# ScalarE takes three batches' statistics and two more key copies, and the hand-over between the first and the second attention is reordered

**Profile.** How to read it: one execution, slowest core, us unless ns; L and a number is a source line. 1 busy time by engine, 2 the same in 40 slices (tenths; PEclk the granted TensorE clock), 3 DMA queues, 4 the chain that set the end, 5 groups by cost and what they waited for, 6 DMA issues and landing times.

```text
span 235.9 us, 4638 instructions; the slowest of 8 cores (231.3 to 235.9 us)
## 1 busy us (share of the span) xinstructions
PE 215.2 (91%) x1704; PEld 146.1 (62%) x1704; DVE 144.8 (61%) x335; ACT 117.0 (50%) x196; POOL 106.9 (45%) x159
## 2 busy tenths in 40 slices
PE   6899689899999999998779789999999999989995
PEld 6775465554544654446757576757767667655885
DVE  2797959996987787412554534656548474625561
ACT  2226232485765756867158424545355553545061
POOL 8672655999920003900431008174371825532062
PEclk9999979999999999999999958999999999999999
DMA  6999401010011000000000000244262533510001
GB/s 129 269 257 289 152 1 46 3 33 11 4 43 37 3 0 0 3 0 3 1 0 0 3 0 3 11 34 33 14 43 13 40 20 29 33 15 0 3 0 47
DMA packets 9607, 9.57 MB, mean 41 GB/s; under 512 B 1328, under 2 KB 7472, under 8 KB 9456
## 3 DMA queue, kind: packets, MB, share of 16 engines
q1 hardware_dynamic: 9584, 9.27, 22.2%
HBM read 6.31 MB, written 0.26 MB: 28 GB/s over the span
## 4 chain that ended last, share of the span: by engine, by line
PE 46%; issue 16%; POOL 15%; SPq 8%; DVE 8%; DMA 4%; ACT 2%; POOLq 0%
PE bank L755 7%; PE bank L720 6%; PE bank L764 6%; POOL a_probs L596 6%; POOL a_probs L588 5%; DMA b_q<-b_k 4%; POOL a_probs L580 3%; PE bank L949 3%; PE bank L841 2%; SPq L428 2%; PE bank L726 1%; PE bank L985 1%; SPq L390 1%; PE bank L777 1%; PE bank L708 1%
## 5 line engine op out<-in xcount | busy, mean ns | idle before, releaser
L1368 DVE TENSOR_REDUCE a_neg_max<-bank 128x1 f32<-128x512 f32 x64 | 41.9, 683 | 10.1 <-PE bank L720 9.8
L1159 ACT ACTIVATE a_probs<-bank 128x512 f32<-128x512 f32 x64 | 36.3, 600 | 18.3 <-PE bank L755 17.3
L1224 ACT ACTIVATE a_probs<-bank 128x1024 f32<-128x1024 f32 (+1 forms) x24 | 22.1, 951 | 25.3 <-PE bank L949 24.6
L580 POOL TENSOR_SCALAR_AFFINE_SELECT a_probs<-a_probs 128x256 f32<-128x256 f32 (+1 forms) x24 | 11.3, 487 | 50.7 <-ACT a_probs L1224 50.7
L553 POOL TENSOR_TENSOR f_rstd<-f_var,minus_half 128x2 f32<-128x2 f32 x8 | 5.5, 707 | 48.0 <-DVE f_var L1415 48.0
L1489 DVE TENSOR_REDUCE a_neg_max<-bank 128x2 f32<-128x768 f32 (+1 forms) x16 | 17.4, 1091 | 9.5 <-PE bank L917 9.5
L960 PE MATMUL bank<-a_probs,x_all 128*64 128x512 f32 (+3 forms) x128 | 20.8, 445 | 0.0
L726 PE MATMUL bank<-a_select 128*128 128x256 f32 x126 | 20.2, 291 | 0.0
L726 PEld LDWEIGHTS bank<-a_select 128*128 128x128 f32 x126 | 18.3, 194 | 2.7 <-ACT a_select L1240 0.8
L764 PE MATMUL bank<-a_probs,a_v_stack 128*32 128x512 f32 x128 | 17.9, 604 | 0.7 <-ACT a_probs L1159 0.7
L449 POOL TENSOR_TENSOR a_rstd<-a_ve,minus_half 128x4 f32<-128x4 f32 x8 | 8.5, 1067 | 14.2 <-DVE a_ve L1319 14.1
(11 more groups left out here) (199 smaller groups left out, 516.7 us busy)
## 6 DMA issues: line engine op xcount, KB each, us to landing
x_all<-in_x_all SPq DMA_DIRECT2D x3, 512.0 KB, 8.8
a_probs<-b_recip_den SPq DMA_DIRECT2D x48, 32.0 KB, 3.4
b_raw<-in_wqk_b SPq DMA_DIRECT2D x1, 1024.0 KB, 15.1
wide_consts<-in_wide SPq DMA_DIRECT2D x1, 704.0 KB, 11.8
x_all<-in_x_all SPq DMA_DIRECT2D x2, 256.0 KB, 3.7
fc_q<-in_fc_q SPq DMA_DIRECT2D x2, 256.0 KB, 12.3
b_raw<-in_wv_b SPq DMA_DIRECT2D x1, 512.0 KB, 11.4
b_wo<-in_wo SPq DMA_DIRECT2D x1, 512.0 KB, 12.1
```

The source lines that it names most:

```text
L580: last = nc.gpsimd.affine_select(out=to, in_=to, compare_op=ALU.is_ge, fill=0.0, base=0, pattern=[[0, 4 // len(blocks)], [1, P]], channel_ ...
L1159: nc.scalar.activation(PR[kt][:, p, :], score_bank(n)[:], ACT.Exp, scale=SCALE_A).then_inc(exp_done, 1)
L1224: nc.scalar.activation(to, src, ACT.Exp, scale=SCALE_B).then_inc(b_exp, 1)
L1368: nc.vector.tensor_reduce(NMW[g % 2][:, qt, 32 * p:32 * p + 1], pM[n % 3][:], AX.X, ALU.max, negate=True)\
```

**Old kernel.**

| what | value |
|---|---|
| time, median of 3 runs | 236.48 us (235.21 to 237.24) |
| the profiled execution | 237.64 us |
| its span, slowest core (core 0) | 235.9 us |
| spans of cores 1 to 7 | 231.9, 234.6, 231.7, 232.9, 231.3, 232.3, 231.8 us |
| granted clock, cores 0 and 2 / the others | 0.978 / 0.993 |
| PE / DVE / ACT / POOL busy on core 0 | 91% / 61% / 50% / 45% |

**Computes.**

```python
x = x + attn_a(layernorm(x))     # 16 heads of 8; rotary; the attention runs over the batch of 8:
                                 # qkv = x @ qkv_w.T + b ; softmax(q k^T * scale) v ; @ proj_w.T + proj_b
x = x + ffn(layernorm(x))        # ffn(x): h = layernorm(x)*gamma + beta
                                 #   z = silu(h @ dequant(fc1) + b1) @ dequant(fc2) + b2 ; x + 0.5*z
x = x + attn_b(layernorm(x))     # 16 heads of 64, causal; sum over heads of softmax(masked) v @ Wo + bo
x = x + ffn(layernorm(x))        # the same ffn again

def _layernorm(x, axis=-1, eps=1e-05):
    m = jnp.mean(x, axis=axis, keepdims=True)
    v = jnp.var(x, axis=axis, keepdims=True)
    return (x - m) / jnp.sqrt(v + eps)
```

**Patch.**

- Mean and centred sum of squares of the last three batches (twelve 128x128 tiles) are taken by ScalarE with summed outputs, 24 instructions; VectorE loses those twelve `bn_stats` and three batches of aggregation. GpSimd gains three small scalings.
- All four key copies of group 0 are made by ScalarE; the two DMA copies go.
- The preparation of groups 1 to 3 moves by up to two steps; the output turning of groups 0 to 2 goes two steps later.
- The output rows of a group are normalized in one VectorE instruction on 128 partitions where there were four on 32, and turned by 16 small matmuls where there were 4 transposes (the projection's weight rows are permuted on the host's side of the layout to match).
- The eight matmuls of `sum_bias` move from steps 31 to 38 behind the last score unit, in place of filler matmuls.
- The Silu table is loaded at step 64; `fc2`, `turn_xt`, `x_final` and the statistics of the feed-forward are reordered; in the second attention's entry both head pairs 0 and 1 are projected ahead of the row maxima, and `max_banks` changes to allow it.

```diff
         RDA = sb("a_recip_den", [P, TT, GP], F32)
-        OX = sb("a_o_rows", [ROWS, GP, TOK, DA], F32)
+        ON = sb("a_o_rows", [P, GP, TT * DA], F32)
         OCT = sb("a_o_cols", [P, N], F32)
...
-        STEPS = {
-            "turn_x0": {2: -12, 3: 8}, "turn_x1": {2: -7, 3: 11},
-            "project": {1: -19, 2: -6, 3: 13},
-            "rotate": {1: -19, 2: -6, 3: 12},
-            "project_v": {0: -18, 1: -11, 2: -4, 3: 14},
-            "turn_v": {0: -13, 1: -8, 2: -2, 3: 15},
-            "values": {0: -13, 1: -6, 2: -2, 3: 14},
-            "select_q": {1: -16, 2: 0, 3: 17}, "select_k": {1: -12, 2: 4, 3: 20},
-        }
-        LAST_STATISTICS = -AHEAD
+        STEPS = {'turn_x0': {2: -10, 3: 8}, 'turn_x1': {2: -7, 3: 11}, 'project': {1: -18, 2: -5, 3: 13}, 'rotate': {1: -18, 2: -5, 3: 12}, 'project_v': {0: -18, 1: -13, 2: -2, 3: 14}, 'turn_v': {0: -15, 1: -9, 2: -2, 3: 15}, 'values': {0: -15, 1: -9, 2: -2, 3: 14}, 'select_q': {1: -14, 2: 0, 3: 17}, 'select_k': {1: -12, 2: 4, 3: 20}}
+        LAST_STATISTICS = -AHEAD + 2
         LATE_BATCHES = 3
...
         POOL_FROM = 3
-        FILL = {UNITS + 3: 6, UNITS + 5: 10, UNITS + 7: 6}
+        BIAS = {UNITS + 3: range(0, 3), UNITS + 5: range(3, NP)}
+        FILL = {UNITS + 7: 6}
         FFN_STEP = 41
...
+        def after_group(k, steps):
+
+            return at_step(k, (20 if k >= UNITS else 22) + steps)
+
         def score_bank(n):
...
-            return (bM, bL, bS)[part] if i == 0 else bM
+            return (bL, bS, bL)[part] if i == 0 else bM
...
                     sp.wait_ge(s_filled, GP * TT)
-                for p in range(GP) if g else (2, 3):
+                for p in range(GP):
                     rows = slice(32 * p, 32 * p + 32)
...
             sp.dma_start(WQK[:], d["wqk_b"]).then_inc(b_w_in, 16)
-            for g in range(NG):
+            for g in range(1, NG):
                 copy_pairs(g)
...
-                pool.wait_ge(a_var_done, b + 1)
+                if b < B - LATE_BATCHES:
+                    pool.wait_ge(a_var_done, b + 1)
+                else:
+                    late = b - (B - LATE_BATCHES)
+                    pool.wait_ge(a_square_by_act, TT * (late + 1))
+                    nc.gpsimd.tensor_scalar(a_ve[:, b], a_ve[:, b], 1.0 / D, EPS, ALU.mult, ALU.add).then_inc(a_var_by_pool, 1)
+                    pool.wait_ge(a_var_by_pool, late + 1)
                 nc.gpsimd.tensor_tensor(a_rstd[:, b], a_ve[:, b], MINUS_HALF[:, 0:TT], ALU.pow).then_inc(a_rstd_done, 1)
...
             def norm(u, batches=range(BPG)):
-                b = slice(u * BPG + batches[0], (u + 1) * BPG)
-                nc.gpsimd.tensor_scalar(a_neg_mean[:, b], a_mv[:, b, :, 0], -1.0, None, ALU.mult).then_inc(a_neg_done, 1)
-                pool.wait_ge(a_neg_done, u)
+                first_b, end = u * BPG + batches[0], min((u + 1) * BPG, B - LATE_BATCHES)
+                if first_b < end:
+                    b = slice(first_b, end)
+                    nc.gpsimd.tensor_scalar(a_neg_mean[:, b], a_mv[:, b, :, 0], -1.0, None, ALU.mult).then_inc(a_neg_done, 1)
+                    pool.wait_ge(a_neg_done, u)
                 pool.wait_ge(a_rstd_done, BPG * (u + 1))
...
                 pool.wait_ge(F.xn_ready, F.count(layer, c))
+                if (layer, c) == (0, 1):
+                    pool.wait_ge(F.ht_lo, F.count(layer, c))
                 nc.gpsimd.tensor_tensor(F.XR[c][:], F.XN[c][:], B2H[:].unsqueeze(1).broadcast_to([P, TU, P]), ALU.add)\
...
             roots(0, 1)
+            root3(0, 0)
             residual(0, 1)
-            root3(0, 0)
             bias_out(0, 0)
...
                 tokens = slice(qt * P, (qt + 1) * P)
-                if n < 2 * TT:
+                if g == 0:
                     pe.wait_ge(pair_copied, p + 1)
                 else:
-                    pe.wait_ge(pairs_in, 16 * (GP * (g + 1) - 2))
+                    pe.wait_ge(pairs_in, 16 * GP * g)
                 nc.tensor.matmul(pM[n % 3][:], QS[g][:, tokens], KP[g][p], start=True, stop=True).then_inc(max_filled, 1)
...
                     pe.wait_ge(exp_done, n - 3)
-                pe.wait_ge(pairs_in, 16 * (GP * (g + 1) - 2))
+                if g == 0:
+                    pe.wait_ge(pair_copied, GP)
+                else:
+                    pe.wait_ge(pairs_in, 16 * GP * g)
                 nc.tensor.matmul(score_bank(n)[:], KP[g][p][:, kt * P:(kt + 1) * P], QS[g], start=True, stop=True)\
...
                     at = (hl * BPG + bl) * ROWS
-                    last = nc.tensor.transpose(pX[:, at:at + ROWS], OX[:, p].rearrange("r j d -> r (j d)"),
-                                               IDENT[0:ROWS, 0:ROWS])
+                    for m in range(TT):
+                        rows = slice(m * ROWS, (m + 1) * ROWS)
+                        last = nc.tensor.matmul(pX[rows, at:at + ROWS], ON[rows, p, :], IDENT[rows, rows],
+                                                start=True, stop=True)
                 last.then_inc(oc_turned, 1)
...
                 if c == 0:
-                    pe.wait_ge(bias_total, 1)
+                    pe.wait_ge(stacked, 2 * NG)
                 else:
...
-            def fc2(layer, c):
+            def fc2(layer, c, parts=range(FT)):
                 to = F.out_banks[c]
-                for t in range(FT):
+                for t in parts:
                     pe.wait_ge(F.silu_done, F.count(layer, c, FT, t + 1))
...
                                                 start=(t == 0 and k == 0), stop=(t == FT - 1), skip_group_check=True)
-                last.then_inc(F.fc2_done, 1)
+                if FT - 1 in parts:
+                    last.then_inc(F.fc2_done, 1)
...
                 pe.wait_ge(b_w_in, 48)
-                pe.wait_ge(stacked, 2 * NG)
-                nc.tensor.matmul(bank[7][:, 0:P], BVW[:, j, :], WO[:, j, :], start=(j == 0), stop=(j == NP - 1))\
+                pe.wait_ge(exp_done, UNITS)
+                nc.tensor.matmul(pS[1][:, 0:P], BVW[:, j, :], WO[:, j, :], start=(j == 0), stop=(j == NP - 1))\
                     .then_inc(bias_sum, 1)
...
                 pe.wait_ge(wqk_ready, i // 2 + 1)
-                if i > 0:
-                    pe.wait_ge(sm_reduced, 1 if i == 1 else 3 * i)
+                if i == 1:
+                    pe.wait_ge(F.xt_lo, F.count(0, 1))
+                elif i > 1:
+                    pe.wait_ge(sm_reduced, 3 * i)
                 to = projected_b(i, qk)
...
                         pe.wait_ge(b_lo, 2 * i + 2)
+                    else:
+                        pe.wait_ge(F.v_copied, 2 * TU)
                 elif i == 0 and part == 1:
-                    pe.wait_ge(F.v_copied, 2 * TU)
+                    pe.wait_ge(b_lo, 2)
                 elif i == 0:
-                    pe.wait_ge(b_lo, 2)
+                    pe.wait_ge(sm_reduced, 1)
                 else:
...
                         pv(g, kt)
-                for half in range(2):
-                    if (g := at_step(k, 20 + half)) is not None:
+                if (g := after_group(k, 0)) is not None:
+                    for half in range(2):
                         turn_out(g, half)
-                if (g := at_step(k, 23)) is not None:
+                if (g := after_group(k, 3)) is not None:
                     turn_rows(g)
-                if 0 <= (j := k - (FFN_STEP - 10)) < NP:
-                    sum_bias(j)
+                if k in BIAS:
+                    for j in BIAS[k]:
+                        sum_bias(j)
                 if k in FILL:
-                    keep_busy(FILL[k], pS[1])
+                    keep_busy(FILL[k], pS[0])
                 if k == FFN_STEP + 2:
...
+            fc2(0, 0, range(0, 2))
             project_out(1)
-            fc2(0, 0)
+            fc2(0, 0, range(2, FT))
+            keep_busy(8, pS[0])
             turn_h(0, 1)
-            keep_busy(8, pS[1])
+            keep_busy(8, pS[0])
             for part in range(2):
...
                 fc1_lo(0, 1, part)
+            turn_xt(0, 0)
             fc2(0, 1)
-            turn_xt(0, 0)
             values(0, 0, 0)
+            values(0, 0, 1)
             turn_xt(0, 1)
-            values(0, 0, 1)
...
             pe.wait_ge(F.xt_hi, F.count(0, 1))
-            project_b(0, 0)
-            project_b(0, 1)
-            values(0, 1, 0)
             pe.wait_ge(masks_set, 9)
...
             pe.wait_ge(ones_set, 3)
-            for part in range(3):
-                smax_unit(0, part)
-            values(0, 1, 1)
+            project_b(0, 0)
+            project_b(0, 1)
             project_b(1, 0)
             project_b(1, 1)
+            smax_unit(0, 0)
+            smax_unit(0, 1)
+            values(0, 1, 0)
+            smax_unit(0, 2)
+            values(0, 1, 1)
             turn_max_b(0)
...
+            def mean_late(n):
+
+                b, t = B - LATE_BATCHES + n // TT, n % TT
+                act.wait_ge(xa_in[b], 16)
+                wait(act, a_mean_by_act, n - 3)
```

(65 more changed lines are left out.)

**Outcome.** New time over old: 0.9557, so faster.

| what | before | after |
|---|---|---|
| time, median | 236.86 us (4 runs, 235.21 to 237.65) | 225.99 us (4 runs, 225.76 to 226.45) |
| ratio | | 0.9557, 95% interval 0.9515 to 0.9599 |
| profiled execution | 237.64 us | 226.45 us |
| span of the slowest core | 235.9 us | 224.6 us |
| spans of the eight cores | 231.3 to 235.9 us | 223.0 to 224.6 us |

The change takes 10.9 us from the median. Two things differ at a glance: every core is faster, and the cores are alike.

The account below looks back on a forecast made before the run. The limit changes by stage, with TensorE full in the loop. From 235.9 us, 4.5 + 1.5 + 0.9 + 0.5 + 4.0 = 11.4 us, or 9.4 from 232, end near 224; with new waits 226.5 us, range 222.5 to 231.5.

Parts of the forecast that it names:

- Entry of the second attention: At the second attention's entry, projecting pair 1 first closes most of TensorE's 2.80 us gap: 2.5 us, plus 1.5 of clock.
- the loss at the entry: TensorE's 2.80 us idling for `low_b` of pair 1 and the next 4 us at clock 0.50, claimed on every core.
- Start: At the kernel's start, the DMA wait, the half clock and twelve VectorE statistics go: 4.5 us for core 0.
- the second figure: At the start, some 2.5 us counted for the other cores, which already have less of the DMA wait.
- the clock's share: At the start, the lower clock of 0.54 behind the DMA wait stretches about 1.7 us of work.
- a wait of one or two microseconds at step -10: At the start, delayed roots and GpSimd's normalization of group 2 hold step -10 back by one or two microseconds.
- the term that was too small: In the full TensorE loop, four bias matmul pieces of about 0.42 us move into filler slots: 1.5 us.
- the term that was too large: At the loop's end, one VectorE instruction for four saves about 0.9 of 1.18 us; the feed-forward's order perhaps 0.5.
- The feed-forward's order: Behind the loop, the feed-forward's new order saves perhaps 0.5 us.
- new waits: Over the whole kernel, new waits eat some of the gain, so the forecast is 226.5 us by the metric.

**Why the prediction was right in total, and where some of its terms were off.**

**The outcome.** Main cause: two waits of TensorE, and the half clock behind them, went away, and a full TensorE list in the loop became shorter. Of the 10.9 us (236.86 to 225.99) the largest part is the entry of the second attention. With that entry's old order alone put back into the changed kernel it took 230.30 us, 4.3 us more. The rest is the start (from the last early transposition to the first exponential), 4.3 us on the core that was slowest before and 1.2 on the median core, and the loop of the first attention, 2.9 us on an ordinary core and 3.5 on that slowest one.

**Entry of the second attention: right, and split too low on the clock.** The prediction said that VectorE's `low_b` of pair 1 stood behind three reductions, that TensorE idled 2.80 us for it and then ran at a clock of 0.50, and that projecting pair 1 first would give 2.5 us for the gap and 1.5 for the clock, 4.0 in all. The old order put back cost 4.3 us; with 22 filler matmuls in its gap, which kept the granted clock at 1.00 on all cores, it cost 2.0 us. So the order is worth 2.0 us and the clock 2.3 (2.0 by the means of the executions in place of the medians). The clock's part is larger because it runs on into the head pairs: the stretch behind the entry took up to 74.87 us with a fall and 73.7 without, on top of up to 1.3 us in the entry itself (14.11 against 12.82). One piece of the entry's gain was not isolated: cores that kept their clock took 13.31 us for it in the old kernel (with ScalarE's copies alone put in), and 12.8 in the new one with the old entry, so 0.5 us come from something else, and the feed-forward before it was reordered as well.

**Not every core falls, but one always did.** The prediction said that the loss at the entry was on every core. The wait was; the fall was not. With the old entry in the changed kernel all eight cores waited 2.80 us, two of them in the profiled execution kept a clock of 1.00 and took 12.8 us for the entry, the others up to 14.11. Why one core falls and another does not stays open. In 19 executions of the kernel before, the cores' mean clocks stand at 1.000, 0.993, 0.985 and 0.978, with median spans of 230.6, 231.8, 233.6 and 234.7 us (27, 76, 39 and 10 of 152 spans). The metric is the slowest of eight, so it reads the two lower groups nearly always. That is the main reason why the time fell by 10.9 us while the median core's span fell by 8.5.

**Start: right size on the slowest core, reason in two parts.** The prediction gave 4.5 us on core 0 for the DMA wait of 3.07 us, the half clock behind it and VectorE's statistics, and 2.5 us on the other cores. Core 0 gained 4.33 us; the other cores but one 0.8 to 1.5, so the second figure was too high. ScalarE's copies alone, put into the kernel before in place of the two on the DMA queue, made the start 20.8 us on every core (it had been 20.8 to 24.6) and took 1.7 us off the time: the wait on the DMA and its clock were the whole excess of the slow cores. Most of that excess is the clock: before, five cores waited 0.45 to 1.74 us for the DMA, kept a clock of 1.00 and took at most 21.45 us for the start, while cores 0 and 2 waited 3.07 and 2.23 us, fell to 0.50 and took 24.3 and 24.6. (The prediction put the clock's share at about 1.7 us, from 3.70 us at a mean of 0.54.) Putting the DMA copies back into the changed kernel cost only 0.5 us and no fall of the clock: the waits there were at most 1.44 us. With the DMA copies and VectorE's statistics both put back two cores in eight fell, one of them behind a wait of 2.62 us. The price of the queue thus depends on what else is in the gap.

**ScalarE's statistics.** The prediction expected them to be partly paid back by a wait of one or two microseconds at step -10 on GpSimd. That wait is there, 0.85 us on core 1. A tile costs ScalarE 1.1 us in four instructions (304 + 197 + 400 + 200 ns) against 0.28 us on VectorE, and still moving them back cost 1.85 us of the start on every core (227.62 us in all): with the statistics on VectorE that engine was busy for 19.3 of the 20 us from 22 to 42, and ScalarE for 6.7. More than half of that price belongs to the new steps of the preparation: with statistics on VectorE the start took 21.8 us under the new steps and 20.8 under the old ones, against 20.0 for the whole change. ScalarE's statistics under the old steps were not tried.

**Loop: the term that was too small.** The prediction counted 1.5 us, all for the bias matmuls. They were worth 1.2 in the loop (put back, the loop was 1.2 us longer and the kernel took 226.85 us). The step that failed is that nothing else in the loop was counted. The output turning, whose two halves of sixteen 36-column matmul instructions now stand together, gave as much: put back in two steps, two steps earlier, it cost 1.2 us in the loop (226.77 us in all). The timelines show how. Before, core 1, the two batches with two long matmuls behind each, 2.08 us from the first start to the next work at 64.75:

```profile
62.67 0.45 PE L777 MATMUL bank<-first_consts,a_o_t 128*32 128x36 f32 x16
63.05 0.50 PE L720 MATMUL bank<-b_wqk_lo,b_q 128*128 128x512 f32 x1
63.39 0.39 PE L755 MATMUL bank<-b_q,b_k 128*128 128x512 f32 x1
63.71 0.45 PE L777 MATMUL bank<-first_consts,a_o_t 128*32 128x36 f32 x16
64.08 0.50 PE L720 MATMUL bank<-b_wqk_lo,b_q 128*128 128x512 f32 x1
64.42 0.40 PE L755 MATMUL bank<-b_q,b_k 128*128 128x512 f32 x1
```

After, core 1, both batches in one and then the long matmuls, the fourth of which gives way at 64.41 in the same rhythm of 0.23 us, 1.60 us in all:

```profile
62.81 0.64 PE L790 MATMUL bank<-first_consts,a_o_t 128*32 128x36 f32 x32
63.38 0.50 PE L730 MATMUL bank<-b_wqk_lo,b_q 128*128 128x512 f32 x1
63.72 0.40 PE L768 MATMUL bank<-b_q,b_k 128*128 128x512 f32 x1
63.95 0.39 PE L730 MATMUL bank<-b_wqk_lo,b_q 128*128 128x512 f32 x1
64.18 0.40 PE L768 MATMUL bank<-b_q,b_k 128*128 128x512 f32 x1
```

Next to a batch the long matmuls follow at 0.34 us from start to start in place of 0.23, and two batches make more such places than one; with the batches themselves that is 0.48 us here.

Both parts make 2.4 of the 2.9 us. Not isolated are 0.5 us in the stretch to the output copy of group 0 (19.34 to 18.85) and 0.3 in that to group 2's (1.5 of gain against 0.8 for the bias and 0.4 for the turning), and whether the turning gains by being in one piece or by coming later was not tried apart.

The last stretch of the loop, to the output copy of group 3, holds two things that the forecast did not have. Before, it took 12.55 us on cores 0, 2, 4 and 6 and 11.97 on the others; the same VectorE instruction in it, `split_h`'s output `f_ht_lo` (L1440), took 1.57 us on the first four and 0.42 on the others. It started within 0.02 us of a GpSimd instruction, and where VectorE's was short GpSimd's took 1.55 us in place of 1.28. On core 0 TensorE waited 0.32 us for it, on core 1 not at all. After, the stretch took 12.16 us on every core, so the odd cores lost 0.19. There the table for Silu is loaded ahead of ScalarE's output copy, and the copy started 1.37 us after the last batch of value matmuls had begun, where it had started 1.13 after it. This is read from the traces; the table load was not tried by itself.

**Behind the loop: the term that was too large.** The prediction gave 0.9 us for one VectorE instruction in place of four and 0.5 for the feed-forward's order. The instruction shrank as said (1.18 to 0.29 us), but the row copy came only 0.43 us sooner after the output copy, which itself came 0.24 later behind the table load: TensorE's list has ten bias instructions of 1.38 us before the row turning, and these end 0.6 us after VectorE is done. With fillers in their place it was no better (3.18 us from the output copy to the row copy, against 3.10). The feed-forward's order then lost 0.18 us in place of winning 0.5: the projection of the second half starts 1.3 us after its row copy is done (104.20 to 105.48), behind half of `fc2`, where it had started 0.4 us after. That reading is from the traces and was not tried by itself.

**How much of the closeness is luck.** On core 0 the prediction's terms make 11.4 us, and its span fell by 12.0. The loop gave 2.0 us more than its term and the head pairs 1.2 that had none of their own; the part behind the loop gave 1.15 less, the loads took 1.1 back, and start and entry together were 0.3 short. That these cancel is luck. So is a part of the last step, from the spans of 224 to 224.5 us that the terms gave to the forecast of 226.5: the prediction set the difference aside for new waits. The slowest span came out at 224.6 us, without such a loss, and the measured time of that execution is 226.45 us, 1.85 longer than the span, as it was 1.7 longer before (237.64 and 235.9).

**The clock.** In these traces the granted clock stands at 1.00 and falls to 0.50 (1.2 GHz of 2.4) on some cores behind waits of TensorE at the start or at the entry; fillers in the gap kept it at 1.00. The Trainium skill, page "TensorE: Matmul & The Clock Gate", section "What's actually happening", says that "the default state is throttled, and activity releases the throttle"; the run with fillers agrees (clock 1.00 on eight cores, 2.3 us less).

**What to carry to other kernels.**

Where the metric is the slowest of several cores, look at every core's clock and span before costing a change: the wait for the DMA at the start cost the median core 0.4 us and two cores over 3.5, because these fell to half clock behind it (18 of 19 executions of the kernel before had a core with a mean clock of 0.985 or below), and a few filler matmuls tell in one run how much of a loss is clock. Moving work from a full engine to an idle one paid here though it takes four times as long there; the schedule around it was moved too, and the two were not tried apart. Count a shortened instruction only as far as the next engine in the chain is free to take its result: here a saving of 0.9 us on VectorE gave 0.43.

**What the runs showed of the hardware that was not expected.**

- The mean clocks of the cores of the kernel before come in steps (1.000, 0.993, 0.985, 0.978), and a step costs 1.1 to 1.8 us of span; the same program on the same chip has cores on different steps in each execution.
- The same wait of TensorE is followed by a fall of the clock on some cores and not on others (with the old entry in the changed kernel, after 2.80 us of waiting, on six of eight in one execution; in another only two had a mean clock below 1.00).
- One and the same VectorE instruction (`f_ht_lo`, 128x256) took 0.42 or 1.57 us beside a GpSimd instruction that started within 0.02 us of it; where it was short, GpSimd's took 1.55 us in place of 1.28. This was so on all cores of the kernel before, four of each kind, and in the kernel before with ScalarE's copies on three and five.
- A ScalarE activation with a summed output comes with a second instruction of 0.20 us, half to two thirds of the activation of a 128x128 tile itself (0.40 and 0.30 us).
- Apart from such falls the kernel repeats closely: in the changed kernel and those made from it, a stretch that is left alone and runs at a clock of 1.00 differs by at most about 0.1 us between cores and kernels, from the last early transposition to the last exponential. The loads ahead of it do not repeat: 19.45 to 21.96 us.
